# Row places of three units in one register load, sums one unit later, layer 2's end by groups and a bf16 count

### Which function is being tuned?

```python
for k, layer in enumerate((L0, L1, L2, L3)):
    h = relu(layernorm(x))
    x = x + layer(h)
# layer 1, per edge
messages = softplus(concat(h[src], h[dst], edge_attr) @ W1 + b1) @ W2 + b2
aggregated = segment_sum(messages, src, N)     # then two small products and a norm over nodes
# layer 2
hw = h @ W
e = exp(leaky(hw @ a_src [src] + hw @ a_dst [dst]) - max)
out = elu(segment_sum(e * hw[dst], src, N) / (segment_sum(e, src, N) + 9e-15))
```

### What was edited?

The row places are laid out in groups of 15 (three units) at a stride of 16 words, and SyncE loads 15 registers once in three units instead of 5 in each. In the second phase every step from the own rows on comes one unit later in its engine's order (own rows 1 to 2, adding them 2 to 3, softplus tail 2 to 3, soft 3 to 4, sums 3 to 4, adding up 4 to 5); turning stays at 1. Layer 2's end is split over 13 groups of four blocks, with the ELU written as max(x, 0) + exp(-relu(-x)) - 1. The count compares bf16 with bf16, with the tile index innermost.

```diff
+TRIO = 3 * H
+TRIO_AT = 16
...
+def drain(*parts):
+
+    for k in range(1, max(lag for _, lag in parts) + 1):
+        for of, lag in parts:
+            if lag >= k:
+                of(ITERS1 - 1, V - 1 + k - lag)
...
-        regs = sb("regs", [P, PLACES_AT + UNITS // 2 * H], I32)
+        regs = sb("regs", [P, PLACES_AT + UNITS // V * TRIO_AT], I32)
...
+        hiTb = lnp[:, :, :].rearrange("p a f -> p (a f)").bitcast(BF16)[:, 0:W2]
+        iotab = lnq[:, :, :].rearrange("p a f -> p (a f)").bitcast(BF16)[:, 0:HB * BLOCKS].rearrange(
+            "p (h t) -> p h t", t=HB)
...
+        def trio_of(row, half, i):
+
+            row += 32 * half
+            return regs[row:row + 1, bass.ds(PLACES_AT + TRIO_AT * i, TRIO)]
+
         def message_rows(sp, i):
 
             for u in range(V):
                 n = V * i + u
-                _, places = nc.values_load_multi_w_load_instructions(
-                    places_of(64, u % 2, V // 2 * i + u // 2), engines=[mybir.EngineType.SP], min_val=0, max_val=LASTBASE,
-                    skip_runtime_bounds_check_because=IN_RANGE)
+                if u % 3 == 0:
+                    _, places = nc.values_load_multi_w_load_instructions(
+                        trio_of(64, u // 3, i), engines=[mybir.EngineType.SP], min_val=0, max_val=LASTBASE,
+                        skip_runtime_bounds_check_because=IN_RANGE)
                 if not first(i):
                     sp.wait_ge(s_seg1, n - V + 1)
                     sp.wait_ge(s_took, n - V + 1)
                 for q in range(H):
-                    sp.dma_start(ring1[u][:, q, :], messages[bass.ds(places[q], P), :]).then_inc(s_edge[u], 16)
+                    sp.dma_start(ring1[u][:, q, :], messages[bass.ds(places[H * (u % 3) + q], P), :]).then_inc(s_edge[u], 16)
...
-                    for of, lag in ((turn_hot, 1), (add_own, 1), (sum_up1, 3)):
+                    for of, lag in ((turn_hot, 1), (add_own, 2), (sum_up1, 4)):
...
-                    for of, lag in ((turned_hot, 1), (soft_tail, 2)):
+                    for of, lag in ((turned_hot, 1), (soft_tail, 3)):
...
-            act.wait_ge(s_fin2, 2)
-            nc.scalar.activation(BT[:, :, :], BT[:, :, :], ACT.Exp).then_inc(s_fin2a, 1)
+
+            def rise2(i):
+                act.wait_ge(s_fin2, 2 + i)
+                act.sem_inc(s_idleA, 1)
+                at = bass.ds(4 * i, 4)
+                step(nc.scalar.activation(CT[:, at, :], BT[:, at, :], ACT.Relu, scale=-1.0))
+                act.sem_inc(s_idleA, 1)
+                nc.scalar.activation(CT[:, at, :], CT[:, at, :], ACT.Exp, scale=-1.0).then_inc(s_fin2a, 1)
+            repeat(act, GROUPS, rise2, done)
...
+            def place_trios(order, table):
+
+                whole = PAIRS // (2 * TRIO)
+                for half in range(2):
+                    row = order + 32 * half
+                    v.tensor_copy(regs[row:row + 1, PLACES_AT:PLACES_AT + TRIO_AT * whole].rearrange(
+                        "p (i q) -> p i q", q=TRIO_AT)[:, :, 0:TRIO],
+                        table[row:row + 1, 0:2 * TRIO * whole].rearrange(
+                            "p (i a q) -> p i a q", a=2, q=TRIO)[:, :, half, :])
+                    at = 2 * TRIO * whole + TRIO * half
+                    n = min(TRIO, PAIRS - at)
+                    step(v.tensor_copy(regs[row:row + 1, PLACES_AT + TRIO_AT * whole:PLACES_AT + TRIO_AT * whole + n],
+                                       table[row:row + 1, at:at + n]))
...
-                    block_rows(oh8[q], HB * (2 * i + q), HB)
+                    v.tensor_tensor(oh8[q].rearrange("p t h -> p (t h)").rearrange("p (h t) -> p h t", t=HB), iotab,
+                                    hiTb[:, bass.ds(HB * (2 * i + q), HB)].unsqueeze(1).to_broadcast([P, BLOCKS, HB]),
+                                    ALU.is_equal).then_inc(s_oh8, 1)
+            v.tensor_copy(iotab, iota[:, 0:BLOCKS].unsqueeze(2).to_broadcast([P, BLOCKS, HB]))
+            step(v.tensor_copy(hiTb, hiT))
...
-            step(v.tensor_reduce(cnt_hi, PS[4][:, 0:HB * BLOCKS].rearrange("p (t h) -> p h t", h=BLOCKS), AX, ALU.add))
+            step(v.tensor_reduce(cnt_hi, PS[4][:, 0:HB * BLOCKS].rearrange("p (h t) -> p h t", t=HB), AX, ALU.add))
...
-                    for of, lag in ((take_payload, 0), (add_pre, 2), (soft, 3), (add_up1, 4)):
+                    for of, lag in ((take_payload, 0), (add_pre, 3), (soft, 4), (add_up1, 5)):
...
-            step(v.tensor_tensor(BT[:, :, :], ACC[:, :, 0:D], spread(small[:, 6, :], NB), ALU.mult))
-            step(v.tensor_scalar(CT[:, :, :], BT[:, :, :], 0.0, None, ALU.max))
-            v.tensor_scalar(BT[:, :, :], BT[:, :, :], 0.0, None, ALU.min).then_inc(s_fin2, 1)
-            dve.wait_ge(s_fin2a, 2)
-            step(v.scalar_tensor_tensor(CT[:, :, :], BT[:, :, :], -1.0, CT[:, :, :], ALU.add, ALU.add))
-            step(v.tensor_tensor(X[:, :, :], X[:, :, :], CT[:, :, :], ALU.add))
+
+            def level2(i):
+                at = bass.ds(4 * i, 4)
+                v.tensor_tensor(BT[:, at, :], ACC[:, at, 0:D], spread(small[:, 6, at], 4), ALU.mult).then_inc(s_fin2, 1)
+            repeat(dve, GROUPS, level2)
+            dve.wait_ge(s_fin2, GROUPS + 1)
+            step(v.scalar_tensor_tensor(X[:, :, :], BT[:, :, :], 0.0, X[:, :, :], ALU.max, ALU.add))
+
+            def add2(i):
+                at = bass.ds(4 * i, 4)
+                dve.wait_ge(s_fin2a, 2 + i)
+                done(v.scalar_tensor_tensor(X[:, at, :], CT[:, at, :], -1.0, X[:, at, :], ALU.add, ALU.add))
+            repeat(dve, GROUPS, add2, done)
+            done.wait()
```

More of the change, by code:

```diff
@@ L927, in _ @@
             repeat(pe, ITERS1, messages1)
[L928 to L931, removed]
+            drain((turn_hot, 1), (add_own, 2), (sum_up1, 4))
             def update(i):
@@ L1228, in _ @@
             repeat(act, ITERS1, messages1, done, peel=2)
-            soft_tail(ITERS1 - 1, V - 2)
-            turned_hot(ITERS1 - 1, V - 1)
-            soft_tail(ITERS1 - 1, V - 1)
+            drain((turned_hot, 1), (soft_tail, 3))
             def update(i):
@@ L1663, in source_numbers @@
                     v.memset(regs[row:row + 1, STRIDE * ITERS:PLACES_AT], BLOCKS - 1)
-                    v.memset(regs[row:row + 1, PLACES_AT + H * ITERS:], 0)
+                v.memset(regs[96:97, PLACES_AT + TRIO_AT * (PAIRS // (2 * TRIO)) + PAIRS % TRIO:], 0)
             def source_places():
                 step(v.tensor_scalar(s_place, s_tile, float(P), float(LASTBASE), ALU.mult, ALU.min))
-                place_units(64, s_place)
+                place_trios(64, s_place)
             def source_first():
@@ L1789, in _ @@
             repeat(dve, ITERS1, messages1, done, peel=2)
[L1790 to L1799, removed]
+            drain((add_pre, 3), (soft, 4), (add_up1, 5))
             dve.wait_ge(s_acc1, UNITS)
```

### Where does the old version spend its time?

How to read it: one execution, slowest core, us unless ns; L and a number is a source line. 1 busy time by engine, 2 the same in 40 slices (tenths; PEclk the granted TensorE clock), 3 DMA queues, 4 the chain that set the end, 5 groups by cost and what they waited for, 6 DMA issues and landing times.

```text
span 5096.7 us, 89321 instructions
## 1 busy us (share of the span) xinstructions
PE 2899.9 (57%) x17877; PEld 2409.2 (47%) x17878; DVE 2994.6 (59%) x9051; ACT 1407.7 (28%) x3703; POOL 3514.3 (69%) x4308
## 2 busy tenths in 40 slices
PE   5755555553466666666688887545555555345540
PEld 1444444442366666566577776334444444334430
DVE  6775555557622222222477777666666666649995
ACT  1000000000322222222477775433333333331110
POOL 1677777773077777777788884067777777457763
PEclk7776666666788988988899999855555555558875
DMA  2111111110033333333333331021122212210001
GB/s 67 38 55 52 52 52 51 52 52 21 14 102 100 100 99 99 100 99 99 83 88 88 88 88 45 25 56 52 52 52 52 52 52 52 31 30 3 3 3 39
DMA packets 361938, 298.06 MB, mean 58 GB/s; under 512 B 82916, under 2 KB 320180, under 8 KB 361510
## 3 DMA queue, kind: packets, MB, share of 16 engines
q0 software_dynamic: 92960, 164.77, 11.8%
q1 hardware_dynamic: 264836, 131.56, 9.9%
q10 hardware_dynamic: 4098, 1.25, 0.1%
HBM read 230.88 MB, written 69.68 MB: 59 GB/s over the span
## 4 chain that ended last, share of the span: by engine, by line
POOL 37%; issue 28%; SPq 10%; DVE 9%; DMA 7%; PE 6%; POOLq 2%; ACT 2%; DVEq 1%; ACTq 0%
POOL mrow L548 11%; POOL rows L548 11%; SPq L437 6%; DMA messages<-mrow,pidx 6%; POOL messages L585 6%; POOL edge L652 5%; SPq L430 3%; POOL idxs L524 1%; PE PS L813 1%; POOL mrow L660 1%; POOL pidx L524 1%; DVE mrow L1438 1%; DVE CT L1465 1%; PE PS L709 1%; DVE mrow L1714 1%
## 5 line engine op out<-in xcount | busy, mean ns | idle before, releaser
L585 POOL DMA_INDIRECT messages<-mrow,pidx x830 | 816.0, 983 | 266.4 <-issue 181.4
L548 POOL DMA_INDIRECT rows<-table,idxs x840 | 805.6, 959 | 260.5 <-issue 204.1
L548 POOL DMA_INDIRECT mrow<-table,idxs x830 | 798.4, 962 | 229.4 <-issue 202.1
L836 PE MATMUL PS<-ident,onehot 128*128 128x128 f32 x830 | 235.4, 317 | 373.7 <-DVE onehot L1513 369.6
L1710 DVE TENSOR_SCALAR mrow<-pay 128x10 f32 (+1 forms) x166 | 27.3, 164 | 710.9 <-DMA messages<-mrow,pidx 710.9
L1505 DVE TENSOR_TENSOR ACC<-ACC,PS 128x129 f32 x830 | 239.8, 289 | 325.7 <-PE PS L739 230.4
L1513 DVE TENSOR_TENSOR onehot<-PS,dst_rel 128x640 f32<-128x640 f32 x474 | 386.9, 816 | 10.5
L652 POOL DMA_INDIRECT edge<-table,idxs x306 | 290.3, 949 | 86.5 <-issue 77.3
L836 PEld LDWEIGHTS PS<-ident,onehot 128*128 128x128 f32 x830 | 131.3, 158 | 403.4 <-DVE onehot L1513 198.2
L739 PE MATMUL PS<-rows,onehot 128*128 128x129 f32 x840 | 172.4, 376 | 232.7 <-DMA rows<-table,idxs 164.5
L1961 DVE SCALAR_TENSOR_TENSOR lnp<-iota,dst_rel,BT 128x128 f32<-128x128 f32 x845 | 294.7, 350 | 2.1 <-issue 1.2
(11 more groups left out here) (478 smaller groups left out, 8598.2 us busy)
## 6 DMA issues: line engine op xcount, KB each, us to landing
edge<-in_edge_attr_dram SPq DMA_DIRECT2D x830, 64.0 KB
rows<-messages SPq DMA_DIRECT2D x280, 66.0 KB
mrow<-messages SPq DMA_DIRECT2D x280, 66.0 KB, 1.8
pay<-messages SPq DMA_DIRECT2D x280, 66.0 KB, 1.8
rows<-table,idxs POOLq DMA_INDIRECT x840
mrow<-table,idxs POOLq DMA_INDIRECT x830, 2.5
messages<-mrow,pidx POOLq DMA_INDIRECT x830
edge<-table,idxs POOLq DMA_INDIRECT x306, 2.3
```

The source lines that it names most:

```text
L548: nc.gpsimd.indirect_dma_start(rings[h // 2][:, j % R, 0:width], None, table[:, :], bass.IndirectOffsetOnAxis(idxs[:, j:j + 1], 0)).then_i ...
L585: nc.gpsimd.indirect_dma_start(messages[:, :], bass.IndirectOffsetOnAxis(pidx[:, j:j + 1], 0), mrow[:, j, :], None, bounds_check=E - 1, oo ...
L836: nc.tensor.transpose(turn_ps(q)[:, 0:P], onehot[:, h * H + q, :], ident[:, :])
```

### What were the times without the change?

| | |
|---|---|
| median of 3 runs | 5110.95 us (5110.47 to 5111.21) |
| profiled execution: own time / span | 5098.55 us / 5096.7 us |
| busy share of the span PE / DVE / ACT / POOL | 57% / 59% / 28% / 69% |
| layer 1's second phase, first to last one-hot of GpSimd | 2480.5 to 3126.9 us |
| count, first comparison to its reduce | 82.43 to 145.97 us |
| GpSimd's idle time before its first gather after the ring is full | 27.47 us, ended by layer 0's first sum at 159.83 us |
| SyncE's register load of five places (ns, min/median/max, x168) | 517/1068/1091 |
| layer 2's end, first multiply to end of last add | 4429.98 to 4464.43 us |

### What was predicted before the run?

The prediction took SyncE's queue to pace layer 1's second phase before, and the rings of waits after, at 4.0 us a unit. It summed 5111 + 25 - 16 (count 9, layer 2's end 7) = 5120 us, range 5080 to 5148.

### Faster or slower?

Slower: a run takes 0.81% more time than it did.

| | before | after |
|---|---|---|
| median | 5110.71 us (5108.04 to 5111.21, 4 runs) | 5151.68 us (5149.04 to 5154.38, 4 runs) |
| profiled execution: own time / span | 5098.55 / 5096.7 us | 5149.04 / 5147.2 us |
| busy share PE / DVE / ACT / POOL | 57 / 59 / 28 / 69% | 57 / 58 / 28 / 68% |
| layer 1's second phase, first one-hot to start of the last adding up | 2480.5 to 3138.6 | 2479.8 to 3196.7 |

The ratio after to before is 1.0081 (95% interval 1.0064 to 1.0099): slower by 41 us at the medians. The two profiled executions are 50.5 us apart, because the one of before lies 12 us under its median; stretches are compared between traces, totals by medians.

What follows compares the result with a forecast made beforehand.

Steps and rivals of the forecast that it cites:

- SyncE's queue sets the pace before: Layer 1's second phase, kernel before: 168 units in about 647 us, 3.85 us each, paced by SyncE's queue; GpSimd needs 3.48.
- One load of fifteen takes 1.3 us: SyncE's register loads: fifteen places at once cost 1.3 us, less than three loads; the queue alone could do 3.15 us a unit.
- the ring through GpSimd: Layer 1's second phase: load issue, take, GpSimd, then turning, own rows and sum take 11.6 to 12.1 us for three units.
- The other ring, from load to load: Layer 1's second phase: load, take to soft part's end 1.87 us, sum 1.28 us; about 7.7 us for two units.
- 4.0 us a unit, 25 us more for the phase: Layer 1's second phase: the pace taken from the two rings, 4.0 us a unit, making the kernel 25 us slower.
- The count gives 9 us: The count's ring of two buffers: a comparison faster by 0.2 us saves 0.1 us a step over 98 steps, less setup.
- Layer 2's end gives 7 us: Layer 2's end: 34.4 us falls to 27 by thirteen short multiplies, the whole add and thirteen short adds; 7 us saved.
- Strongest way to faster: Layer 1's second phase: later turning hides PE's wait for ScalarE; GpSimd's pace, 3.7 us a unit, 25 us less, 5070 us.

### Why the prediction had the side right and the size wrong

The kernel became slower because the sums of layer 1's second phase come one unit later. With six slots, the loads of unit n wait for the sum of unit n-6; later sums let the loads run only two units ahead instead of three. Putting the lags back in the changed kernel, with the load of fifteen places kept, took it to 5021.4 us. That is 0.9842 of the 5100.0 us that the kernel before took in the same comparison, where the changed kernel is at 1.0081 of its own: the lags cost 122 us there. On the kernel before, the later lags alone cost 47.6 us (5147.6 for 5100.0). They also turn the load of fifteen around: in the traces it takes 60 us off the phase with the old lags (656.3 to 596.3 us) and adds 7 us with the later ones (709.9 to 716.9).

In the changed kernel two rings of waits can set the pace. One goes through GpSimd: a unit's load, VectorE's taking of its keys, GpSimd's one-hots, turning, own rows, and the sum that frees a slot for the unit three later. The other goes from load to load without GpSimd: a unit's load, the taking of its keys, what VectorE and TensorE do behind it for older units, and the sum that frees a slot for the unit two later. The steps, one by one:

- *SyncE's queue sets the pace before, 3.85 us a unit.* Right: with the lags as before, the load of fifteen alone brought GpSimd's pace from 3.87 to 3.51 us a unit.
- *One load of fifteen takes 1.3 us.* It took 1.37 us. The Trainium skill (Runtime: NRT & Kernel Launch, section Instruction fetch mechanics) gives about 200 ns a register for register loads, in bulk too; by that, an estimate, fifteen would take 3.0 us. The old load of five at 1.07 us (214 ns a register) is near it, the new one is not: 92 ns a register. The page speaks of loads from HBM; here the values lie in SBUF.
- *Later sums take ring depth, and the ring through GpSimd then costs 11.6 to 12.1 us for three units.* The mechanism and this size were right: with VectorE adding the own rows ahead of taking the keys, which opens the other ring, this one showed at 11.82 us, and GpSimd's pace was 3.98 us a unit.
- *The other ring, from load to load, gives about 7.7 us for two units.* This is the step that failed. It takes 8.2 us where nothing else stands in it and 8.44 us on average (units 12 to 155 of the trace), and it is the one that sets the pace. I let the sum wait only for the soft part (1.87 us after the take). But TensorE works in order, and ahead of that sum stand the own rows of another unit; these need one PSUM place that VectorE empties only after it has taken the keys, so they start 1.38 us after the take (2805.30 to 2806.68) and the sum 1.22 us after them, at 2.60 us, not at about 2.0. With VectorE adding the own rows ahead of the take, a one-line change, the kernel took 5101.1 us, 1.0003 of before: 40 us less than the changed kernel.
- *4.0 us a unit, 25 us more for the phase.* GpSimd's pace was 4.21 us and the phase 58.8 us longer. This is the mis-sized term, by 34 us. The average of 8.44 us for two units gives 4.22. The trace has its parts: 4.23 us from issue to take, 1.41 to the own rows, 1.21 to the sum, 1.28 for the sum and 0.31 to the next issue. The last is 0.18 us in two units of three and 0.56 us in the third, where the load of fifteen stands between. By an estimate that load makes 0.19 us in three units (0.38 in one issue of three, and a ring spans two units), some 11 of the 59 us; I had put about 0.25 on it (11.8 us for three units, where 7.7 for two is 11.55). So the ring itself was mis-sized, not the load in it.
- *The count gives 9 us.* GpSimd's first delayed gather came 8.97 us earlier (159.83 to 150.86). The Trainium skill (VectorE: DVE Perf Modes, section The perf-mode tier table) has tensor_tensor at twice the rate with bf16 operands and at the plain rate with fp32; the comparison of 392 columns went from 567 to 364 ns by the medians, a factor of 1.56, which agrees in kind. Not all of the 9 us was still there later: in the changed kernel's trace the second message phase starts 0.7 us earlier than before, in that of the kernel with layer 2's end and the count alone 7.7 us. The changed kernel with the lags undone, with the own rows added first, and with the keys last are the same program up to that phase, and it starts 4.8, 5.5 and 8.9 us earlier in them. These are single executions, and where the rest went is left open.
- *Layer 2's end gives 7 us.* It gave 11.4 us (34.4 to 23.0): short operations of 512 columns come every 0.61 us on VectorE where I had allowed 0.77. Together, count and end alone made the kernel 20.9 us faster than before.
- *Strongest way to faster: the later turning hides TensorE's wait for ScalarE and the phase falls to GpSimd's pace.* The turning is not later in this change; the own rows behind it are. The wait was replaced by one of 1.13 us for VectorE's adding. GpSimd's pace was to be had, but by the load of fifteen with the old lags.

The sum, 5111 + 25 - 16 = 5120 us, would with the measured stretches read 5111 + 59 - 20 = 5150, against 5151.7 measured. That it comes so near is in part luck: the same stretches make 38 of the 50.5 us between the two traces, and the 12 us that are missing there are made up for by the 12 us by which the trace of the kernel before lies under its median.

### What carries over to other kernels?

A ring of k slots does not look k units ahead: count from the step that frees a slot, in the order of each engine's queue, to the load that must wait for it. Each unit of lag between take and release is a unit of prefetch lost, and a lag meant to hide a short wait (here 0.45 us of TensorE for ScalarE, before most own rows) can cost more than it hides. When working out such a ring, put in everything that stands ahead in the same queue, work of other units too; the order of two steps in one engine was worth 40 us here. With the keys put last of all it cost 150 us the other way, by an estimate more than half of it through TensorE's clock, which fell to its lower level behind the longer waits.

### What did the runs show of the hardware?

The time of a register load went with where the values start, not only with their number. Five values, laid out at a stride of five words, took 1.07 us as a rule and 0.52 us in some loads. Among the first, in the chain of waits of the kernel before:

```profile
2504.81 0.52 SPq L430
...
2508.16 0.52 SPq L430
...
2511.90 1.07 SPq L430
```

The short ones came twice in every eight, where the unit's places start at a multiple of four words: 41 of these 42 loads took 0.52 to 0.54 us (the first of all 0.73), and the other 126 took 1.06 us or more. In the same kernel TensorE loads five block numbers from a table at a stride of eight words, and all 168 of these loads took 0.58 to 0.76 us. Fifteen values at a stride of sixteen words took 1.37 us. A stride of eight words for the old loads of five would by this take about 0.52 us each, an estimate; it was not tried, and no run changed the start alone.

TensorE's clock followed its waits. With the keys taken last, TensorE idled 2.55 us ahead of the turning at 2801.23; ten matmuls of the own rows took 2.49 us behind it, at a granted clock of 0.50, where they took 1.38 us in the changed kernel at 1.00.
